# The half swap of the rotary embedding: two VectorE copies or two transfers within SBUF

### Which function is being tuned?

```python
def apply_rope(x):            # x1, x2: the two halves of a head's 128 channels
    ...
    x1, x2 = (x[..., :half], x[..., half:])
    return jnp.concatenate([x1 * cos - x2 * sin, x1 * sin + x2 * cos], axis=-1)
...
scores = jnp.einsum('bqhd,bkhd->bhqk', q, k) / math.sqrt(D)   # causal mask, softmax
...
scale = jnp.mean(jnp.abs(weight))
w_t = jnp.clip(jnp.round(weight / (scale + EPS)), -1.0, 1.0)   # the feed-forward weight, times scale
```

### What does the change do?

For every K or Q unit after the start phase (104 of 128), SyncE waits for the eviction and begins two transfers within SBUF that do the crosswise copy; VectorE waits for them instead of copying. In the start phase VectorE copies as before. SyncE's part stands at the head of each ring step, before its loads and stores of that step.

```diff
+QSTART = sum(u < NSTART for u in ROPES)
...
+        dHs = [sem(f"dHs{i}") for i in range(3)]
...
                     e.wait_ge(aU, u + 1)
-                    e.tensor_copy(rr[0:64, 512:1024], rr[64:128, 0:512]).then_inc(vC, 1)
-                    e.tensor_copy(rr[64:128, 512:1024], rr[0:64, 0:512]).then_inc(vC, 1)
+                    if u < NSTART:
+                        e.tensor_copy(rr[0:64, 512:1024], rr[64:128, 0:512]).then_inc(vC, 1)
+                        e.tensor_copy(rr[64:128, 512:1024], rr[0:64, 0:512]).then_inc(vC, 1)
...
-                    e.wait_ge(vC, 2 * q + 2)
+                    if u < NSTART:
+                        e.wait_ge(vC, 2 * q + 2)
+                    else:
+                        e.wait_ge(dHs[q % 3], 32 * ((q - QSTART) // 3 + 1))
...
+                def swap_halves(u):
+                    q = ROPE_OF[u]
+                    rr = RR[q % 3]
+                    e.wait_ge(aU, u + 1)
+                    e.dma_start(out=rr[0:64, 512:1024], in_=rr[64:128, 0:512]).then_inc(dHs[q % 3], 16)
+                    e.dma_start(out=rr[64:128, 512:1024], in_=rr[0:64, 0:512]).then_inc(dHs[q % 3], 16)
...
                 for i in range(R):
+                    for u in ENDS[i - 1] if i else []:
+                        if UNITS[u][0] in ("K", "Q"):
+                            swap_halves(u)
                     if i in QA_AT:
                         load_wf(nload)
```

### Where does the old version spend its time?

The page is one execution under the profiler, slowest core; times in us unless marked ns, Lnnn a source line. Parts: engine busy times, 40 slices in busy tenths (PEclk is TensorE's granted clock), DMA queues, the critical chain, the costliest instruction groups (busy, mean ns, idle before and its releaser), DMA issues.

```text
span 1508.3 us, 24461 instructions; the slowest of 8 cores (1496.0 to 1508.3 us)
## 1 busy us (share of the span) xinstructions
PE 1405.5 (93%) x7842; PEld 766.5 (51%) x7986; DVE 772.8 (51%) x1301; ACT 581.6 (39%) x770; POOL 117.1 (8%) x96
## 2 busy tenths in 40 slices
PE   1588499999999999999999999998999999999999
PEld 1355374475475466466456457443444444444444
DVE  4565226846845855976985995885630010110111
ACT  4354156666666645545545555554420000000000
POOL 1000000000000000000000000001411122122110
PEclk9999799999999999999999999999999999999999
DMA  9940534344443332386386465319455263355254
GB/s 266 176 148 30 62 63 100 70 99 98 85 97 73 75 53 29 94 145 126 99 137 130 99 121 122 94 44 264 133 144 198 65 152 133 74 140 123 83 153 128
DMA packets 173130, 170.58 MB, mean 113 GB/s; under 512 B 72400, under 2 KB 138064, under 8 KB 170832
## 3 DMA queue, kind: packets, MB, share of 16 engines
q1 hardware_dynamic: 104416, 113.17, 27.0%
q0 software_dynamic: 57792, 33.56, 17.5%
q10 hardware_dynamic: 10800, 22.29, 4.1%
HBM read 157.45 MB, written 36.70 MB: 129 GB/s over the span
## 4 chain that ended last, share of the span: by engine, by line
PE 76%; DVE 10%; DMA 6%; issue 4%; SPq 2%; ACT 1%; DVEq 0%; POOL 0%; ACTq 0%; POOLq 0%
PE pj L350 20%; PE pj L340 14%; PE sc L466 7%; PE sc L449 5%; PE pj L466 4%; PE pv L466 4%; DVE tt L646 3%; PE pv L449 3%; PE pj L449 3%; PE pj L330 3%; DMA wq_s<-wq 2%; PE sc L384 2%; PE pv L408 2%; PE pv L407 2%; PE sc L383 2%
## 5 line engine op out<-in xcount | busy, mean ns | idle before, releaser
L552 ACT ACTIVATE et<-sc,bias 128x1024 bf16<-128x1024 f32 x320 | 314.4, 984 | 221.8 <-PE sc L384 135.5
L340 PE MATMUL pj<-wv_s,xnT 128*128 128x256 bf16 x2048 | 244.5, 274 | 18.1 <-DMA wv_s<-wv 17.7
L350 PE MATMUL pj<-xnT,wk_s 128*128 128x512 bf16 x1001 | 240.9, 382 | 16.8 <-DMA wk_s<-wk 15.7
L350 PE MATMUL pj<-xnT,wq_s 128*128 128x512 bf16 x1002 | 241.2, 382 | 2.8 <-DMA wq_s<-wq 1.8
L340 PEld LDWEIGHTS pj<-wv_s,xnT 128*128 128x128 bf16 x2048 | 199.7, 98 | 56.9 <-issue 18.6
L350 PEld LDWEIGHTS pj<-xnT,wk_s 128*128 128x128 bf16 x1024 | 100.0, 98 | 131.5 <-issue 18.8
L646 DVE TENSOR_TENSOR tt<-rr,tab_s 128x1024 bf16<-128x1024 bf16 x128 | 156.8, 1225 | 13.7 <-DVE rr L640 0.5
L350 PEld LDWEIGHTS pj<-xnT,wq_s 128*128 128x128 bf16 x1024 | 100.0, 99 | 117.4 <-issue 5.8
L666 DVE TENSOR_TENSOR acc<-acc,et 128x1024 f32<-128x1024 f32 x96 | 118.9, 1239 | 49.2 <-ACT et L552 46.9
L522 ACT ACTIVATE rr<-pj 128x512 bf16<-128x512 f32 x128 | 76.1, 595 | 143.1 <-PE pj L350 138.8
L732 DVE TENSOR_TENSOR ob<-sc,xa 128x512 f32<-128x512 f32 x32 | 22.1, 692 | 185.1 <-PE sc L466 185.1
(11 more groups left out here) (96 smaller groups left out, 1529.0 us busy)
## 6 DMA issues: line engine op xcount, KB each, us to landing
wst<-wf SPq DMA_DIRECT2D x64, 512.0 KB, 4.6
xst<-x SPq DMA_DIRECT2D x16, 1024.0 KB, 8.6
xa<-x SPq DMA_DIRECT2D x64, 256.0 KB, 3.9
y<-ob ACTq DMA_DIRECT2D x64, 256.0 KB, 3.8
wk_s<-wk POOLq DMA_DIRECT2D x8, 1024.0 KB, 11.5
wq_s<-wq POOLq DMA_DIRECT2D x8, 1024.0 KB, 12.6
wv_s<-wv POOLq DMA_DIRECT2D x8, 1024.0 KB, 10.6
wtT_scr<-wtT SPq DMA_DIRECT2D x32, 256.0 KB, 3.9
```

Of the source, the lines that this page charges most:

```text
L340: mm = e.matmul(bank[:, (k // 16) * 256:(k // 16 + 1) * 256], cols(xnT, eb * S + tile * 128, 128, NT * S), cols(wv, eb * 256, 256, NT * 25 ...
L350: mm = e.matmul(bank[:, :], cols(w, s * 256 + (a % 2) * 128, 128, NT * 256), cols(xnT, s * S + c * 512, 512, NT * S), start=(s == 0), stop ...
L552: e.activation(out=ET[x % NET][:, 0:n], in_=sc[:, 0:n], func=AF.Exp, scale=INV_SQRT_D, bias=bias3[:, :]).then_inc(aE, 1)
```

### How long did it take before?

| what | before |
|---|---|
| time, median of 3 runs | 1511.84 us (1510.5 to 1532.96) |
| the profiled execution | 1509.87 us, span 1508.3 us |
| TensorE (PE) busy | 1405.5 us, 93% |
| VectorE (DVE) busy | 772.8 us, 51% |
| ScalarE (ACT) busy | 581.6 us, 39% |
| DMA | 170.58 MB, mean 113 GB/s |

### Did it help?

Slower: a run takes 8.0% more time than it did.

The kernel after takes 1635.74 us against 1512.62 us before, a ratio of 1.0796 with a 95% interval of 1.0731 to 1.0862: slower by 8%, some 123 us. The forecast was 1518 us, at most 1543 us.

The account below looks back on a forecast made before the run. TensorE was taken to bound the kernel between 300 and 980 us; 60 us of VectorE copies saved next to nothing, and waits behind loads added 8 us (20 at most) to 1512 us: predicted 1518 us, range 1508 to 1543.

Parts of the forecast that it names:

- the one thing that is added: In VectorE's in-order queue: masks and sums that TensorE needs two steps later stand behind each rotation's wait; taken as 8 us.
- the slack that it gave VectorE: At each rotation in the ring: 2.35 us of lag where VectorE is loaded, plus about one ring step, 2.59 us.
- step 3: In VectorE's queue: a lag, once there, swallows later waits, so 8 us was taken instead of 20 us at most.
- the 32 swaps right behind a 512 KB load: In SyncE's queue: they land some 6.8 us after issue, leaving 1.9 us where a mask comes next; 20 us at most.
- The lag of 2.35 us: Where VectorE is loaded, it comes to a rotation 2.35 us after the eviction has ended, covering a 2.2 us landing.
- The strongest way to slower: In the ring: all 104 swaps stall VectorE past the slack, half a microsecond of TensorE each, 1564 us; slower 0.18.

### Why was the prediction wrong?

The main cause: VectorE waits in its in-order queue for the swap of a rotation (the two transfers that take the place of its two copies). It can multiply 2.7 us after the end of the eviction at the least and often far later (a swap landed up to 10.2 us after its issue), and behind that wait stand the masks that TensorE needs. On core 4 VectorE is held 256.2 us in front of the 112 changed rotations, where the copies and their waits held it 114.5 us, and the kernel loses 123 us. With the swaps left as they are and only VectorE's turn for the rotation put two ring steps (some 5 us) later, the kernel took 1529.33 us: 106 us of the loss come back.

The prediction named this wait as the one thing that is added, and rightly had TensorE not wait for the rotated tiles themselves. What failed is the slack that it gave VectorE (steps 1 and 2) and what a lag leads to (step 3).

1. *VectorE is not the limit (busy 122 of 150 us), so its time is worth next to nothing, and about one ring step of slack is left.* This step failed first. For the gain it was not tested: no run left the copies out without a wait in their place. For a loss it is false. The 150 us mix stretches of K and Q units, where the rotations are, with stretches of V units, where there are none. The kernel before, core 4: a K and Q stretch of the first phase (before any ternary work), one of the second, and the V stretch behind it (us; busy us of PE, PEld, DVE, ACT, POOL; clock; DMA share; GB/s):

```profile
469.00:543.00 74.00, 73.29 (x367) 35.67 (x373) 57.62 (x104) 43.29 (x61) 2.28 (x2) 1.00 0.29 64
705.00:781.00 76.00, 73.55 (x368) 35.73 (x374) 69.18 (x121) 38.07 (x50) 2.28 (x2) 1.00 0.53 110
781.00:824.00 43.00, 42.73 (x329) 32.15 (x334) 24.58 (x36) 23.04 (x31) 1.14 (x1) 1.00 0.69 127
```

   and the same stretches of the kernel after:

```profile
488.00:567.00 79.00, 74.69 (x381) 36.40 (x380) 47.02 (x73) 40.49 (x58) 2.28 (x2) 0.98 0.36 80
751.00:854.00 103.00, 81.65 (x393) 38.65 (x391) 59.81 (x90) 38.62 (x52) 2.33 (x2) 0.90 0.47 102
854.00:904.00 50.00, 47.29 (x334) 32.76 (x332) 23.69 (x35) 24.25 (x31) 1.14 (x1) 0.97 0.62 130
```

   Where the rotations of the second phase are, VectorE was busy for 69.18 of 76 us, 91%: 6.8 us of room for 16 rotations, 0.4 us each. The stretch grows from 76 to 103 us with less VectorE work in it. In the first phase, with 57.62 of 74 us busy, there are 16.4 us of room for 16 rotations, and the stretch grows by 5 us. That it is VectorE's time, and not the transfers, is shown by the kernel before with the copies made four times and no transfer in their place: 1707.28 us, 196 us longer for 213 us more of VectorE's time.

2. *A swap lands 2.2 us after its issue, and VectorE comes to the rotation 2.35 us after the eviction anyway; only the 32 swaps right behind a 512 KB load, landing after 6.8 us, cost something: 8 us, 20 us at most.* The lag of 2.35 us was read from one rotation. In the trace of the kernel before (core 4) VectorE comes to the 112 rotations 0.9 us after the eviction's end in the median, to 31 of them before it, and to only 25 as late as 2.35 us. A lone swap needs 2.7 us, as its second half is issued half a microsecond behind the first. So swaps with nothing in front of them cost a wait too, which the sum put at nothing. The term that it did count was sized too large: in the kernel after (core 4) 23 swaps are issued right behind a load and land 4.4 us after their first issue in the median, the other 89 after 2.6 us. Even so, with those loads cut to 64 KB the kernel took 1595.74 us: 40 us came back, twice the prediction's most.

3. *The lag, once there, swallows later waits.* In the second phase the opposite happened. SyncE waits in its queue for VectorE's ternary work and for the transpose, so a VectorE that lags holds up the next swap (up to 10.1 us from eviction to issue), and that swap holds up VectorE. With SyncE's transposes and reloads moved two steps and its stores three steps later the kernel took 1583.39 us, 52 us less than the change. The prediction looked at the place of the swap in SyncE's step, at its head, and not at what SyncE waits for in the step before.

4. *Not in the prediction: the weight loads of another queue.* With GpSimd's 1 MB load just begun beside it, and a 512 KB load in front of it, a swap landed after 9.65 us. With the swaps begun by ScalarE, where nothing holds them and no load stands in front, the kernel took 1578.58 us, and with the 1 MB loads and the 512 KB loads cut as well, 1532.57 us: 46 us are traffic beside the swap. The Trainium skill, page "DMA: Bandwidth & Descriptors", section "Queues, rings and completion order", says that each DMA engine goes round-robin between the queues that have work for it. The traces agree so far as another queue did not free the swaps of the loads (on core 4 they land 3.27 us after their second issue in the mean from SyncE's queue and 3.21 us from ScalarE's); they do not show the order of packets.

5. *The strongest way to slower, 1564 us, by half a microsecond per swap.* Right in kind, over twice too small: 123 us over 112 swaps are 1.1 us each. From the first changed rotation to the last, on core 4, TensorE was idle for 7.4 us before and is idle for 93.1 us after, 92.0 us of it until VectorE has made a mask or an output. For the same work it was busy for 773.2 us and is now for 811.8 us: slower matmuls at a mean granted clock of 0.95 instead of 1.00. The two together are 124 us.

The three shares (52 us for SyncE's hold, 40 us for the loads in the same queue, 46 us for traffic once the hold is gone) come from separate cuts and overlap; they do not add up to the loss.

### What carries over to other kernels?

An engine off the critical path has slack only where it is idle; read its busy share in the stretch where the change acts, not in one that mixes in easier work, and read a lag from all instances, not from one. Handing an in-order engine's small copy to a DMA turned 0.6 us of work into a wait of 2.7 us at least. The Trainium skill ("DMA: Bandwidth & Descriptors", section "Rules for kernel authors") advises to issue a DMA early, compute, and wait for it late. This case agrees: putting the engine's turn for the result two ring steps later took the kernel from 1635.74 to 1529.33 us, which is still 1.1% above the copies. Before a transfer is put into a queue, list what that queue waits for: if it waits for the engine that will wait for the transfer, a lag feeds itself.

### What did the runs show of the hardware?

Two transfers of 64 KB within SBUF took SyncE 1.1 us to issue (0.46 and 0.57 us), and the second landed 2.0 us after its issue at the least, up to 10.2 us beside weight loads. From ScalarE's queue the issue took 0.47 and 0.62 us, and on core 4 the landing was much the same for the two (1.9 us at the least, 2.1 us median, 7.9 us at most).
